# Spreading early weight loads over the slots and moving tile loads to another queue in a selective-scan layer

**Trace summary.** The page is one execution under the profiler, slowest core; times in us unless marked ns, Lnnn a source line. Parts: engine busy times, 40 slices in busy tenths (PEclk is TensorE's granted clock), DMA queues, the critical chain, the costliest instruction groups (busy, mean ns, idle before and its releaser), DMA issues.

```text
span 1379.5 us, 16706 instructions; the slowest of 8 cores (1367.3 to 1379.5 us)
## 1 busy us (share of the span) xinstructions
PE 1082.5 (78%) x4352; PEld 434.5 (31%) x4352; DVE 1329.2 (96%) x820; ACT 1189.5 (86%) x1897; POOL 125.9 (9%) x198
## 2 busy tenths in 40 slices
PE   4676777878768787888886888888977788887966
PEld 2222322333223332333332333333322333332322
DVE  6888999999979999999999999999999999999997
ACT  3986999998959999899888999899989889799771
POOL 1200000010110100110010111000000000111100
PEclk9887887899979999889999999978989999999998
DMA  9993325445772336424544433732443235364412
GB/s 271 164 136 90 69 53 152 112 79 102 127 106 76 90 92 129 114 70 111 113 97 107 115 103 81 156 82 68 123 115 73 61 85 126 81 147 93 88 46 69
DMA packets 94395, 143.96 MB, mean 104 GB/s; under 512 B 31120, under 2 KB 55248, under 8 KB 94304
## 3 DMA queue, kind: packets, MB, share of 16 engines
q0 software_dynamic: 28544, 79.44, 28.6%
q1 hardware_dynamic: 65760, 63.45, 18.0%
HBM read 101.45 MB, written 35.65 MB: 99 GB/s over the span
## 4 chain that ended last, share of the span: by engine, by line
DVE 25%; issue 23%; ACT 23%; PE 16%; DMA 10%; SPq 1%; another core or an unknown queue 1%; DVEq 1%; ACTq 0%
DVE h L715 21%; ACT da L878 14%; DMA u<-u 6%; PE pS L489 4%; PE pB L456 3%; DMA xnT<-xn 2%; PE pC L466 2%; PE pX L500 1%; DVE y L731 1%; ACT L878 1%; DMA xin<-x 1%; PE pO L500 1%; ACT rs L928 1%; PE pX L503 1%; PE pO L503 1%
## 5 line engine op out<-in xcount | busy, mean ns | idle before, releaser
L715 DVE TENSOR_TENSOR_SCAN h<-da,u 128x2056 f16<-128x2056 f16 x256 | 1119.8, 4424 | 21.9 <-PE pS L489 8.4
L878 ACT ACTIVATE da<-dl,consb 128x512 f16<-128x512 f16 x1024 | 651.6, 711 | 4.9 <-DVE dl L734 4.1
L489 PE MATMUL pS<-h,eye 128*128 128x512 f16 x1024 | 293.8, 415 | 232.4 <-DVE h L715 231.7
L489 PEld LDWEIGHTS pS<-h,eye 128*128 128x128 f16 x1024 | 95.7, 102 | 395.9 <-issue 313.7
L456 PE MATMUL pB<-xin,wx 128*128 128x512 f16 x512 | 172.5, 498 | 0.6 <-ACT Bf L899 0.6
L466 PE MATMUL pC<-xin,wx 128*128 128x512 f16 x512 | 126.0, 390 | 0.0
L476 PE MATMUL pR<-xnT,win 128*128 128x512 f16 x512 | 122.4, 382 | 0.0
L359 POOL DMA_DIRECT2D yt<-ost x56 | 48.9, 879 | 788.0 <-ACT ost L939 716.2
L456 PEld LDWEIGHTS pB<-xin,wx 128*128 128x128 f16 x512 | 55.2, 118 | 97.0 <-issue 75.1
L878 ACT ACT_TABLE_LOAD x63 | 80.8, 1283 | 1.1
L830 ACT ACT_TABLE_LOAD x41 | 52.6, 1283 | 28.0 <-PE pX L424 21.3
(11 more groups left out here) (142 smaller groups left out, 992.9 us busy)
## 6 DMA issues: line engine op xcount, KB each, us to landing
wo<-wos POOLq DMA_DIRECT2D x56, 512.0 KB, 6.7
xt<-x POOLq DMA_DIRECT2D x48, 512.0 KB, 7.9
u<-u SPq DMA_DIRECT2D x62, 384.0 KB, 3.4
yt<-xt SPq DMA_DIRECT2D x60, 256.0 KB, 5.3
yt<-ost POOLq DMA_DIRECT2D x56, 256.0 KB, 5.1
wx<-w_x POOLq DMA_DIRECT2D x15, 256.0 KB, 24.0
xnT<-x SPq DMA_DIRECT2D x4, 512.0 KB, 6.8
da<-w_in SPq DMA_DIRECT2D x4, 512.0 KB, 11.6
```

Source lines behind the costliest of these rows:

```text
L489: mm = te.matmul(pS[s % 2][:, :], eye[:, :], h[:, n * SEG + 2:(n + 1) * SEG], start=(n == 0), stop=(n == NST - 1))
L715: v.tensor_tensor_scan(h[:, g * GW:(g + 1) * GW], da[:, g * GW:(g + 1) * GW], u[p][:, :], 0.0, op0=ALU.mult, op1=ALU.add).then_inc(v_scan, 1)
L878: sc.activation(da[:, n * SEG + 2:(n + 1) * SEG], dl[s % 2][:, :], AF.Exp, scale=cc(C_AL + k * NST + n)).then_inc(act_da, 1)
```

**Starting point.**

- median of 3 runs: 1377.86 us
- the profiled execution's own time: 1381.22 us
- its span on the slowest core (core 2): 1379.5 us
- spans of the 8 cores: 1367.3 to 1379.5 us
- VectorE busy (DVE): 1329.2 us, 96%
- ScalarE busy (ACT): 1189.5 us, 86%
- TensorE busy (PE): 1082.5 us, 78%
- DMA engines, mean busy share, 20 to 100 us: 0.96 to 1.06
- DMA engines, mean busy share, 400 to 1200 us: 0.39 to 0.43

**Reference program.**

```
xn = layernorm(x)                                   # x: 16 x 2048 x 1024
x_in, res = silu(xn @ W_in[:1024].T), xn @ W_in[1024:].T
dlt_raw, B, C = split(x_in @ W_x.T)                 # 16, 1024, 1024 columns
delta = clip(softplus(dlt_raw @ W_dt.T + b), 1e-5, 0.1)
h[t]  = clip(h[t-1] * exp(A * delta[t]) + B[t] * delta[t] * x_in[t], -100, 100)   # 16 states a channel
y[t]  = sum_states(h[t]) * C[t] + D * x_in[t]
out   = x + (y * silu(res)) @ W_out.T + ffn(xn)     # ffn: two 512-wide tensor-train weights, one complex product
```

**Modification.** The loads of x and W_out tiles move from the GpSimd queue to the sync queue, where they stand behind the broadcast of u of the same slot. The weights that the GpSimd queue loads are sent in eight parts: two at the start, the third after the first scan, and one in each of slots 1 to 5, after the u of the next slot has landed. The casting copy of W_out is cut into eight, sent in slots 2 to 7. In the prologue the first chunk's LayerNorm is done in two halves of two tiles, ScalarE takes tiles 0 and 1 and VectorE tiles 2 and 3 (they were the other way round), and three of four tiles of the second chunk are applied before, instead of after, VectorE's work of slot 0.

```diff
--- before.py
+++ after.py
@@ -265,6 +265,29 @@
                              in_=x_d.ap()[0, TC + t * 128:TC + (t + 1) * 128, :]).then_inc(d_x01[1][t], 16)
             sy.dma_start(out=g1[0:64, 0:128], in_=g1_d.ap()).then_inc(d_g, 16)
 
+            def load_x(q):
+                kind, c, t, _ = x_uses[q]
+                if q >= 2:
+                    k2, c2, t2, _ = x_uses[q - 2]
+                    if k2 == "st":
+                        sy.wait_ge(act_st, (c2 - 2) * NTT + t2 + 1)
+                    else:
+                        sy.wait_ge(act_ap, (c2 - 2) * NTT + t2 + 3)
+                b, ci = divmod(c, NCHB)
+                sy.dma_start(out=xt[q % 2][:, :],
+                             in_=x_d.ap()[b, ci * TC + t * 128:ci * TC + (t + 1) * 128, :]
+                             ).then_inc(d_x[q % 2], 16)
+
+            def load_wo(c, m):
+                i = c * DCH + m
+                if i >= 2:
+                    sy.wait_ge(pe_o, i - 1)
+                else:
+                    sy.wait_ge(d_wos, 16 * DCH)
+                    sy.wait_ge(d_wff, 32)
+                    sy.wait_ge(pe_w, 8)
+                sy.dma_start(out=wo[i % 2][:, :], in_=wos_d.ap()[m]).then_inc(d_wo[i % 2], 16)
+
             def transpose(c, t):
                 sy.wait_ge(act_ap, (c - 2) * NTT + t + 3)
                 if c == 3 and t == 0:
@@ -275,6 +298,7 @@
                     out=bass.AP(xnT[c % 4], t * 128, [[DCH * TC, 128], [TC, DCH], [1, 128]]),
                     in_=xn[:, :]).then_inc(d_t[c % 2], 16)
 
+            load_x(0)
             for s in range(0, NSL):
                 if 2 <= s + 1 < NSL:
                     p = (s + 1) % 2
@@ -282,6 +306,11 @@
                     sy.dma_start(
                         out=bass.AP(u[p], SEG + 2, [[GW, 128], [SEG, GRP - 1], [1, TC]]),
                         in_=bass.AP(u[p], 2, [[GW, 128], [0, GRP - 1], [1, TC]])).then_inc(d_u[p], 16)
+                for q, (_, _, _, su) in enumerate(x_uses):
+                    if su == s + 1:
+                        load_x(q)
+                for (c, m) in out_at[s + 1]:
+                    load_wo(c, m)
                 if s < NOUT:
                     c, m = divmod(s, DCH)
                     b, ci = divmod(c, NCHB)
@@ -303,7 +332,7 @@
                             in_=bass.AP(wf16[i], 0, [[DCH * TC, 128], [D, 4], [1, D]])).then_inc(d_wff, 16)
 
                 if s == NSL - 11:
-                    sy.wait_ge(d_wos, 16)
+                    sy.wait_ge(d_wos, 16 * DCH)
                     sy.wait_ge(d_wff, 32)
                     sy.wait_ge(pe_x, NSL)
                     for m in range(DCH):
@@ -328,29 +357,6 @@
             gp.iota(iota_f[1], [[0, 128]], channel_multiplier=1,
                     allow_small_or_imprecise_dtypes=True).then_inc(g_io, 1)
 
-            def load_x(q):
-                kind, c, t, _ = x_uses[q]
-                if q >= 2:
-                    k2, c2, t2, _ = x_uses[q - 2]
-                    if k2 == "st":
-                        gp.wait_ge(act_st, (c2 - 2) * NTT + t2 + 1)
-                    else:
-                        gp.wait_ge(act_ap, (c2 - 2) * NTT + t2 + 3)
-                b, ci = divmod(c, NCHB)
-                gp.dma_start(out=xt[q % 2][:, :],
-                             in_=x_d.ap()[b, ci * TC + t * 128:ci * TC + (t + 1) * 128, :]
-                             ).then_inc(d_x[q % 2], 16)
-
-            def load_wo(c, m):
-                i = c * DCH + m
-                if i >= 2:
-                    gp.wait_ge(pe_o, i - 1)
-                else:
-                    gp.wait_ge(d_wos, 16)
-                    gp.wait_ge(d_wff, 32)
-                    gp.wait_ge(pe_w, 8)
-                gp.dma_start(out=wo[i % 2][:, :], in_=wos_d.ap()[m]).then_inc(d_wo[i % 2], 16)
-
             def accumulate(c, m):
                 i = c * DCH + m
                 b, ci = divmod(c, NCHB)
@@ -367,28 +373,33 @@
                     out=pre[m], in_=bass.AP(xt_d, b * D * T + m * 128 * T + ci * TC, [[T, 128], [1, TC]]),
                     accum_op=ALU.add).then_inc(d_res, 16)
 
-            gp.wait_ge(d_wx[0], 16)
-            for k in range(8):
-                if k + 1 < 8:
+            def load_weights(k):
+
+                if k + 1 < DCH:
                     gp.dma_start(out=w_x[k + 1][:, :], in_=wx_d.ap()[k + 1]).then_inc(d_wx[k + 1], 16)
                 gp.dma_start(out=w_x[8 + k][:, :], in_=wx_d.ap()[8 + k]).then_inc(d_wx[8 + k], 16)
                 gp.dma_start(out=w_in[8 + k][:, :], in_=win_d.ap()[8 + k]).then_inc(d_win[8 + k], 16)
-                if k == 0:
-                    load_x(0)
-                if k == 3:
-                    load_x(1)
-            gp.dma_start(out=bass.AP(wos_d, 0, [[2 * D, DCH * 128], [1, D]]),
-                         in_=bass.AP(wo_d, 0, [[D, DCH * 128], [1, D]])).then_inc(d_wos, 16)
+
+            def cast_wo(m):
+                gp.dma_start(out=wos_d.ap()[m, :, 0:D], in_=wo_d.ap()[m]).then_inc(d_wos, 16)
+
+            gp.wait_ge(d_wx[0], 16)
+            load_weights(0)
+            load_weights(1)
+            gp.wait_ge(v_scan, 1)
+            load_weights(2)
             for s in range(0, NSL):
                 for (c, m) in out_at[s - 1]:
                     accumulate(c, m)
                 for (c, m) in pre_at[s - 1]:
                     residual(m)
-                for (c, m) in out_at[s + 1]:
-                    load_wo(c, m)
-                for q, (kind, c, t, su) in enumerate(x_uses):
-                    if su == s + 1 and q >= 2:
-                        load_x(q)
+
+                if 1 <= s <= 7:
+                    gp.wait_ge(d_u[(s + 1) % 2], 16 * ((s + 1) // 2))
+                    if s + 2 < DCH:
+                        load_weights(s + 2)
+                    for m in ((), (), (0,), (1,), (2,), (3,), (4, 5), (6, 7))[s]:
+                        cast_wo(m)
             for (c, m) in out_at[NSL - 1]:
                 accumulate(c, m)
             gp.wait_ge(d_acc[0], 16 * NOUT // 2)
@@ -549,10 +560,10 @@
                     mm.then_inc(pe_y, 1)
 
             def transpose(c, t):
-                if c == 0 and t >= 2:
-                    te.wait_ge(act_ap, t - 1)
+                if c == 0 and t < 2:
+                    te.wait_ge(act_ap, t + 1)
                 else:
-                    te.wait_ge(v_ap, t + 1 + 2 * c)
+                    te.wait_ge(v_ap, t - 1 + 4 * c)
                 for k in range(DCH):
                     mm = te.transpose(xT_ps[c][t][:, k * 128:(k + 1) * 128],
                                       xn01[t][:, k * 128:(k + 1) * 128], eye[:, :])
@@ -634,18 +645,19 @@
                 v.wait_ge(v_msq, c - 1)
                 v.tensor_sub(var[p][:, :], sumsq[p][:, :], msq[:, :]).then_inc(v_var, 1)
 
-            def ln_nmr(c):
+            def ln_nmr(c, h0=0, h1=NTT):
                 p = c % 2
-                v.wait_ge(act_rs, c + 1)
+                v.wait_ge(act_rs, c + 2 if c else h1 // 2)
                 if c < 2:
-                    v.scalar_tensor_tensor(nmr[p][:, :], mv[c].rearrange("p (t j) -> p j t", j=2)[:, 0, :], -1.0,
-                                           rstd[p][:, :], op0=ALU.mult, op1=ALU.mult).then_inc(v_nmr, 1)
+                    v.scalar_tensor_tensor(nmr[p][:, h0:h1],
+                                           mv[c].rearrange("p (t j) -> p j t", j=2)[:, 0, h0:h1], -1.0,
+                                           rstd[p][:, h0:h1], op0=ALU.mult, op1=ALU.mult).then_inc(v_nmr, 1)
                 else:
                     v.scalar_tensor_tensor(nmr[p][:, :], sumx[p][:, :], -1.0 / D, rstd[p][:, :],
                                            op0=ALU.mult, op1=ALU.mult).then_inc(v_nmr, 1)
 
-            def ln_stats(c):
-                for t in range(NTT):
+            def ln_stats(c, t0=0, t1=NTT):
+                for t in range(t0, t1):
                     q = c * NTT + t
                     v.wait_ge(d_x01[c][t], 16)
                     if q:
@@ -663,11 +675,13 @@
                 v.wait_ge(d_win[m], 16)
                 v.tensor_copy(w_in[m][:, :], win_f[m]).then_inc(v_win, 1)
 
-            ln_stats(0)
-            ln_nmr(0)
-            v.wait_ge(v_nmr, 1)
-            ln_apply(0, 0)
-            ln_apply(0, 1)
+            ln_stats(0, 0, 3)
+            ln_nmr(0, 0, 2)
+            ln_stats(0, 3, 4)
+            ln_nmr(0, 2, 4)
+            v.wait_ge(v_nmr, 2)
+            ln_apply(0, 2)
+            ln_apply(0, 3)
             cast_win(0)
 
             def evac_xT(c, t):
@@ -675,7 +689,7 @@
                 v.tensor_copy(bass.AP(xnT[c], t * 128, [[DCH * TC, 128], [TC, DCH], [1, 128]]),
                               xT_ps[c][t].rearrange("p (k j) -> p k j", j=128)).then_inc(v_xT, 1)
 
-            for t in range(2):
+            for t in range(2, NTT):
                 evac_xT(0, t)
             for m in range(1, 8):
                 cast_win(m)
@@ -687,6 +701,11 @@
             ln_stats(1)
             v.wait_ge(v_win, 11)
```

(32 more changed lines are left out.)

**After the run.** Change in run time: -1.1%.

The changed kernel took 1363.8 us (median of 4 runs, 1362.68 to 1364.53); the kernel before took 1378.61 us on the same chip (4 runs, 1376.71 to 1380.62). The ratio is 0.9892, 95% interval 0.9875 to 0.9909: 14.8 us less.

The account below looks back on a forecast made before the run. VectorE, busy for 96% of the span, was taken to bound the kernel, so only its idle time could be won. 11.6 us of early waits plus 1 us made 12.6 us: 1377.9 to 1365.3 us, predicted as 1365, range 1356 to 1376.

Parts of the forecast that it names:

- the cast beside the weights and x tiles: First 160 us: weights, x tiles and a 2,048 KB cast of W_out (70.4 us to land) share the DMA engines with small broadcasts.
- term of 11.6 us: Early VectorE waits, 6.1 us for the broadcast of u and 5.5 us for a ScalarE copy; nearly all of both go.
- the change acts in the first 160 us: Place of the expected gain: the bulk of the early DMA load moves behind the early broadcasts.
- a stall of 8.4 us near the middle: Slowest core's loss behind TensorE's 12.7 us wait for a transpose; may go or come again elsewhere, sets most of the range.
- The new prologue was given 1 us: Halved LayerNorm and earlier applies fill VectorE's 4.6 us wait for dl; counted as 1 us, not 2.4.
- ScalarE binds right after the first scan: ScalarE's exponentials bind again right after the first scan, the reason to count 1 us for the prologue, not 2.4.
- The other side: 512 KB tiles ahead of transposes and broadcasts in one queue cause two more 8.4 us stalls, about 1382 us; slower: chance 0.07.
- a slot is long enough for the tiles to be through: Sync queue: broadcasts are issued a slot of about 21 us apart, so the tiles should be through before the next.

**Why the prediction was right, and where a term was mis-sized.**

The change made the kernel 14.8 us faster (1378.61 to 1363.8 us, ratio 0.9892, interval 0.9875 to 0.9909); 12.6 us and 1365 us were forecast. There are two main causes, of about equal worth: a large copy in the way of the early slots (removed alone, 0.48% less time) and the place of the x and W_out tile loads (moved alone, 0.40%). Together they gave 0.84% of the whole change's 1.08%.

**First, one 2,048 KB casting copy of W_out stood in the early slots' way.** It took 70.4 us to land on core 2; the broadcast of u that slot 2 needs met it and landed in 18.8 us, and an x tile queued behind it landed 50.1 us after its issue, 1.5 us after the copy. With that copy alone cut up and sent after the broadcasts, the weights still in one burst, the ratio was 0.9952 (1367.45 beside 1374.38 us), and the early waits of the scans were gone on all eight cores. Sending the weights by slot as well gave 0.9956: no further gain, though the broadcast then landed in 3.0 to 3.2 us instead of 4.2 to 8.7 us. Whether it is the cutting or the later start of the copy that counts was not separated. The forecast named the cast beside the weights and x tiles and did not tell them apart. Its term of 11.6 us was the sum of two waits of VectorE, for u (6.1 us) and for a copy of ScalarE (L861) that came late because ScalarE had stood 11.9 us for an x tile (5.5 us). Both went entirely, as it said. But it was read on one core: over the eight cores the scans' waits between 60 and 160 us were 5.6 to 11.6 us, 7.8 us at the median. With the copy moved the fifth slot's second scan began 9.2 us sooner (137.5 instead of 146.7 us, medians of the cores), and the median core's span fell by 7.8 us (1368.3 to 1360.5 us, medians over all runs). The term was some 4 us too large.

**Second, x and W_out tiles left the GpSimd queue, where they had met the last transpose of a chunk.** The forecast said that the change acts in the first 160 us, and that a stall of 8.4 us near the middle, on the slowest core, "may go or come again elsewhere"; it gave that no term. That is the step that was mis-sized. In the kernel before TensorE waited 8.0 to 23.4 us a core for transposes, the longest time 12.7 us, and the stalls took more than 4 us from VectorE on three cores of eight: 8.4 us on core 2, straight from TensorE, and 5.8 and 4.7 us on cores 0 and 7, by way of ScalarE. With the copy alone moved they still came (up to 6.1 us on a core), and with the new prologue alone too (up to 7.2 us). With the tiles alone on the sync queue TensorE's waits fell to 0 to 3.5 us a core and no scan waited over 0.4 us from 200 us on; the time was 1368.71 beside 1374.38 us, ratio 0.996.

What each part is worth can be read from the spans of all eight cores (medians over all runs). Before, the median core took 1368.3 us and the slowest ended 4.8 us later. With the copy alone moved these were 1360.5 and 5.2 us: every core gains, the spread stays. With the tiles alone moved they were 1364.3 and 2.6 us: the spread shrinks, but the median core gains 4.0 us too. An x tile no longer stands in one queue behind the copy, no scan waits early on for ScalarE, and the scans' early waits are 4.5 us instead of 7.8. The copy's move takes that same early wait away. So with both (1362.94 beside 1377.18 us, ratio 0.9916, 0.9891 to 0.994) the median core took 1359.9 us beside 1367.8, no less than with the copy alone, and the slowest ended 2.0 us later instead of 5.9: what the tiles add there is the spread, 3 to 4 us. That the ratios of the two parts alone multiply to 0.9912, close to 0.9916, does not show that their waits are separate.

**The closeness of the sum is in part luck.** The 11.6 us for the early waits was about 4 us too much, and the late stalls, put at nothing, were worth 3 to 4 us on the slowest core. The two errors cancel. Core 2, on which the forecast rested, had both in one execution: its early waits of 6.1 and 5.5 us and its late one of 8.4 us add to 20.0 us, and its span went from 1379.5 to 1359.5 us, a match of one execution of each kernel.

**The new prologue was given 1 us, and that cannot be told from nothing.** Alone it took 1376.69 beside 1374.38 us, ratio 1.0014 (1.0001 to 1.0026), although the first scan began 2.3 us sooner (46.4 beside 48.7 us, one profiled execution of each); the median core's span over all runs was 1368.9 beside 1368.3 us, and where the earlier start went is not shown. A worth of it is hinted at where the early waits are gone: the fifth slot's second scan began at 135.9 us with the whole change and at 137.2 us with only the copy and the tiles moved. But these two kernels differ also in when the weights are sent, and the intervals of their ratios overlap, so a gain of about 1 us is possible and not shown. The forecast's reason, that ScalarE binds right after the first scan, is half borne out: VectorE's wait for dl fell from 4.6 to 0.4 us, but 2.7 us for rstd came instead.

**The other side did not come.** The forecast's danger was that tiles of 512 KB in one queue with broadcasts and transposes would cause two more stalls of 8.4 us and a time of 1382 us. Issued at the start of the slot they do not: a broadcast of the first 200 us lands in 3.3 us in the median, and TensorE waits at most 1.1 us for transposes. Its argument, that a slot is long enough for the tiles to be through, held. With the tiles of the changed kernel issued just ahead of the transpose instead, the danger is seen in part: the transposes of the slowest core need 9.9 us instead of 6.1 us to land and TensorE waits 12.0 us a core, but in pieces of 4.7 us at most, no scan waits over 0.4 us for TensorE's sums, and the time stays (1361.89 beside 1377.18 us, ratio 0.9901, 0.9875 to 0.9926).

**What stays open.** Why the old order stalled for over 10 us at a time and the kernel with the tiles just ahead of the transpose for under 5: it too issued tiles and transpose together, but from one queue, and with less beside them than the two stores, two W_out tiles and the x tile of before. So it is shown that moving the tiles ended the late stalls, and not whether by the queue or by the moment. Tiles on the GpSimd queue sent at the start of the slot would tell the queue from the crowding; this was not tried.

**What to carry to other kernels.**

Where one engine is over 95% busy, list its few idle stretches on every core, not only on the slowest: a wait that is there on all cores is worth its median, and one that strikes a different core each time is worth what it adds to the slowest. A large transfer that nobody needs soon can be cut up and started behind the small ones that somebody waits for; here doing so to that one copy gave all that moving the weights too could give. Do not queue an urgent tile behind such a transfer. Prefetches issued at the start of a stage, behind its urgent small transfer, kept TensorE from waiting here; issued beside the transfer that the next stage begins with, in the same queue, they made it wait 12.0 us a core, which did not cost the kernel time. Before calling a close forecast right, check its terms one by one: two misses can cancel.

**What the runs showed of the hardware.**

- A burst of weight blocks, 23.6 us each to land in the median, did not make VectorE wait for a broadcast issued at 75 to 79 us (it landed in 4.2 to 8.7 us); with the copy behind them it did (16.1 to 21.4 us). The DMA engines were full from 60 to 80 us in both cases (1.06 and 1.05); from 80 to 100 us they were at 1.02 with the copy and at 0.45 with it cut up (core 2 before, core 4 of the other).
- An x tile issued at 63.8 us in the queue of the copy landed at 113.9 us, the copy at 112.4 us. In the other queue, beside the same copy, it landed in 20 to 23 us.
- A transpose's transfer that lands in 3.1 us at best took 18.6 us with five other transfers issued within 5.1 us around it; just behind its own queue's tiles it took at most 13.5 us.
- Waiting of TensorE is not a loss by itself: 12.0 us a core in waits of up to 4.7 us cost nothing that could be measured, while one wait of 12.7 us cost VectorE 8.4 us.
- The granted clock of TensorE was 0.81 to 0.85 on the eight cores of the changed kernel's profile and 0.88 to 0.91 before. The last wait of VectorE for pS, near the end, was 4.4 us on the four cores at 0.81 to 0.82, 2.6 to 3.1 us on the four at 0.83 to 0.85, and 2.7 to 2.8 us before. Between 200 and 1300 us VectorE was idle for 0.4 to 2.4 us a core all the same.
